# Four-layer graph network: the last layer's turned penalties read from PSUM by the score pass, and a new order of the steps

**Profiler page.** The page is one execution under the profiler, slowest core; times in us unless marked ns, Lnnn a source line. Parts: engine busy times, 40 slices in busy tenths (PEclk is TensorE's granted clock), DMA queues, the critical chain, the costliest instruction groups (busy, mean ns, idle before and its releaser), DMA issues.

```text
span 1906.5 us, 40140 instructions
## 1 busy us (share of the span) xinstructions
PE 1802.4 (95%) x13700; PEld 1685.0 (88%) x13700; DVE 1746.7 (92%) x4800; ACT 1597.8 (84%) x3720; POOL 1054.6 (55%) x1427
## 2 busy tenths in 40 slices
PE   4799999999999999999999999999999999999985
PEld 3789999999999999999999999999989999999974
DVE  4789999999999999999999999999999999999873
ACT  3678888889888889888889888889988888988865
POOL 3334556665556665555665455666545666555545
PEclk8899999999999999999999999999999999999997
DMA  5000111100111110111110111110111110011000
GB/s 193 1 1 1 45 46 45 45 15 32 46 45 46 45 34 13 45 45 45 46 40 7 46 45 45 45 46 5 42 46 45 45 45 28 19 45 46 12 12 23
DMA packets 53513, 72.57 MB, mean 38 GB/s; under 512 B 1728, under 2 KB 36544, under 8 KB 53312
## 3 DMA queue, kind: packets, MB, share of 16 engines
q1 hardware_dynamic: 53312, 70.00, 11.3%
HBM read 53.22 MB, written 16.78 MB: 37 GB/s over the span
## 4 chain that ended last, share of the span: by engine, by line
ACT 42%; DVE 40%; PE 11%; issue 6%; DMA 1%; POOL 1%; SPq 0%; POOLq 0%; DVEq 0%; ACTq 0%
DVE prob L478 11%; ACT prob L371 10%; ACT prob L367 7%; DVE ht_lo L488 5%; ACT tp L381 3%; PE ps L547 3%; DVE stats L464 3%; DVE stats L463 3%; ACT th L381 3%; PE ps L549 2%; PE ps L548 2%; ACT edge L364 2%; ACT ht_hi L347 2%; DVE prob L532 2%; ACT h L357 2%
## 5 line engine op out<-in xcount | busy, mean ns | idle before, releaser
L312 POOL TENSOR_TENSOR ht_lo<-h,ht_hi 128x256 fp32r<-128x256 f32 x384 | 342.8, 903 | 564.3 <-ACT ht_hi L354 529.9
L549 PE MATMUL ps<-ht_hi,pl 128*128 128x256 f32 x1536 | 433.3, 282 | 0.0
L371 ACT ACTIVATE prob<-prob,neg_max 128x512 f32<-128x512 f32 x384 | 309.2, 805 | 1.6 <-DVE neg_max L500 1.5
L500 DVE CUSTOM_DVE_ANT_0 prob<-prob,pen 128x512 f32<-128x512 f32 x384 | 298.5, 783 | 11.7 <-ACT prob L367 11.7
L549 PEld LDWEIGHTS ps<-ht_hi,pl 128*128 128x128 f32 x1536 | 291.3, 190 | 0.0
L478 DVE TENSOR_SCALAR prob<-xs,mean_var,rstd 128x256 f32<-128x256 f32 x512 | 284.5, 595 | 4.0 <-POOL rstd L308 4.0
L367 ACT ACTIVATE prob<-ps,h 128x512 f32<-128x512 f32 x384 | 276.6, 739 | 2.9 <-PE ps L607 1.5
L583 PE MATMUL ps<-ident,prob 128*128 128x128 f32 x1280 | 192.4, 277 | 50.2 <-DVE prob L478 47.2
L547 PE MATMUL ps<-wg_hi,ht_hi 128*128 128x258 f32 x768 | 234.1, 305 | 1.0 <-DVE ht_lo L488 1.0
L347 ACT ACTIVATE ht_hi<-ps 128x512 fp32r<-128x512 f32 x320 | 190.0, 604 | 53.7 <-PE ps L583 48.0
L583 PEld LDWEIGHTS ps<-ident,prob 128*128 128x128 f32 x1280 | 146.4, 142 | 88.1 <-issue 58.4
(11 more groups left out here) (91 smaller groups left out, 5810.6 us busy)
## 6 DMA issues: line engine op xcount, KB each, us to landing
prob<-adj SPq DMA_DIRECT2D x32, 1024.0 KB, 5.2
xs<-x SPq DMA_DIRECT2D x32, 512.0 KB, 3.7
out<-xs SPq DMA_DIRECT2D x32, 512.0 KB, 3.7
tprob<-L_gnn_a SPq DMA_DIRECT2D x2, 256.0 KB, 7.5
prob<-L_gnn_w_root SPq DMA_DIRECT2D x2, 256.0 KB, 8.1
prob<-L_gnn_w_rel SPq DMA_DIRECT2D x2, 256.0 KB, 7.4
tprob<-L_gnn_W SPq DMA_DIRECT2D x1, 256.0 KB, 4.4
h<-L_gnn_W SPq DMA_DIRECT2D x1, 256.0 KB, 8.8
```

Of the source, the lines that this page charges most:

```text
L312: pool.tensor_tensor(ht_lo[s][:, t, :], h[s][:, t, 0:D], ht_hi[s][:, t, 0:D].bitcast(F32), ALU.subtract).then_inc(whl_ready[s], 1)
L371: act.activation(prob[s][:, t, :], prob[s][:, t, :], ACT.Exp, scale=-1.0, bias=neg_max[s][:, t:t + 1], accum_out=row_sum[s][:, t:t + 1])\
L500: dve.tensor_tensor_reduce(prob[s][:, t, :], prob[s][:, t, :], penalties[s][:, t, :], -1.0, -LOWEST, ALU.add, ALU.min, neg_max[s][:, t:t + ...
L549: mm = pe.matmul(acc, ll, rh, start=False, stop=(j == len(pairs) - 1))
```

**Timings so far.**

| | before |
|---|---|
| time, median of 3 | 1905.39 us (1905.32 to 1905.4) |
| profiled execution: its time / its span | 1908.27 / 1906.5 us |
| TensorE matmul busy | 1802.4 us, 95% |
| VectorE busy | 1746.7 us, 92% |
| ScalarE busy | 1597.8 us, 84% |
| GpSimd busy | 1054.6 us, 55% |
| granted TensorE clock, mean | 0.987 |

**Task.**

```python
h = jnp.maximum(_layernorm(x), 0.0); x = x + gat0(h, adj)      # relu, softmax over axis 2
h = jnp.maximum(_layernorm(x), 0.0); x = x + gat1(h, adj)      # softmax over axis 2
h = jnp.maximum(_layernorm(x), 0.0); x = x + conv(conv(h))     # elu after each
h = jnp.maximum(_layernorm(x), 0.0); x = x + gat3(h, adj)
# gat3:
h = einsum('bnf,fo->bno', x, W); s1 = h @ a1; s2 = h @ a2
e = leaky_relu(s1[:, :, None] + s2[:, None, :], 0.2)
att = softmax(where(adj > 0, e, -9e15), axis=1)
return elu(einsum('bij,bjo->bio', att, h))
```

**Patch.** The copy step `pt` is gone. The `pp` steps stand in the last layer, after its last feature product was read (`wh_ready`); `qq` of layer 3 takes its penalties out of bank 1, and the second `pp` waits until the first two `qq` of that layer are done. The counts of `pt_ready` are adjusted to two fewer per graph. The plan of every engine is a new one, and the start times are 61.834 instead of 64.77 units apart. `pen1` stays, for layer 1.

```diff
+        def turned_penalties(s):
+            return ps[s][:, 1, :].bitcast(BF16).rearrange("p (j i) -> p j i", j=2)
...
-                elif what == "pt":
-                    if t == 0:
-                        act.wait_ge(q_ready[s], 12 * n + 8)
-                    act.wait_ge(pt_ps[s], 10 * n + 8 + t + 1)
-                    act.activation(pen1[s][:, 2 * t:2 * t + 2, :],
-                                   ps[s][:, 1, :].bitcast(BF16).rearrange("p (j i) -> p j i", j=2), ACT.Copy)\
-                        .then_inc(pt_ready[s], 1)
...
                 elif what == "qq":
-                    penalties = pen0 if i == 0 else pen1
+                    if i == 3:
+                        penalties = turned_penalties(s)[:, t % 2, :]
+                    else:
+                        penalties = (pen0 if i == 0 else pen1)[s][:, t, :]
                     if t == 0:
                         if i == 0:
                             dve.wait_ge(masks_ready[s], 3 * n + 1)
                         elif i == 1:
                             dve.wait_ge(masks_ready[s], 3 * n + 2)
-                        else:
-                            dve.wait_ge(pt_ready[s], 14 * n + 10)
+                    if i == 3:
+                        dve.wait_ge(pt_ps[s], 10 * n + 8 + t // 2 + 1)
                     dve.wait_ge(leaky_ready[s], 12 * n + 4 * g + t + 1)
-                    dve.tensor_tensor_reduce(prob[s][:, t, :], prob[s][:, t, :], penalties[s][:, t, :],
+                    dve.tensor_tensor_reduce(prob[s][:, t, :], prob[s][:, t, :], penalties,
                                              -1.0, -LOWEST, ALU.add, ALU.min, neg_max[s][:, t:t + 1])\
                         .then_inc(q_ready[s], 1)
...
                     elif i == 2:
-                        pe.wait_ge(pt_ready[s], 14 * n + 10)
+                        pe.wait_ge(pl_ready[s], 12 * n + 8)
...
                 elif what == "pp":
                     if t == 0:
                         pe.wait_ge(masks_ready[s], 3 * n + 1)
-                        pe.wait_ge(pl_ready[s], 12 * n + 8)
+                        pe.wait_ge(wh_ready[s], 12 * n + 12)
                     else:
-                        pe.wait_ge(pt_ready[s], 14 * n + 9)
+                        pe.wait_ge(q_ready[s], 12 * n + 10)
```

Of the plans, the lines of TensorE around `pp` (the other engines' plans are re-ordered in the same way):

```diff
-    99.467:pd:1:2 103.074:pp:0:0 103.942:pd:1:3 118.295:tn:2:0 125.672:pp:0:1 127.458:tn:2:1 130.905:wc:0:0
+    133.186:pd:1:2 135.266:pd:1:3 142.256:tn:2:0 146.836:tn:2:1 153.483:wc:0:0 153.994:wc:0:1 157.325:wc:0:2
...
-    207.305:vl:3:2 207.970:vl:3:3 210.290:ot:3:0 253.275:pd:3:0 255.018:pd:3:1 255.305:pd:3:2 257.317:pd:3:3
+    231.748:ot:3:0 233.691:pp:0:0 246.518:pp:0:1 271.988:pd:3:0 275.232:pd:3:1 277.382:pd:3:2 279.740:pd:3:3
```

More of the change, by code:

```diff
@@ L19 @@
 GAT_OF_LAYER = {0: 0, 1: 1, 3: 2}
[L24 to L28, removed]
@@ L29 @@
-DVE_PREPARE = [(16.34, 'g0', 0), (18.99, 'g1', 0), (32.50, 'g3', 0)]
-POOL_PREPARE = [(35.98, 'lo3', 0), (41.24, 'cl', 0), (41.26, 'cl', 1), (41.28, 'cl', 2), (41.30, 'cl', 3)]
-PE_PLAN = """
[L32 to L35, removed]
-    99.467:pd:1:2 103.074:pp:0:0 103.942:pd:1:3 118.295:tn:2:0 125.672:pp:0:1 127.458:tn:2:1 130.905:wc:0:0
-    131.995:wc:0:1 134.188:wc:0:2 135.798:wc:0:3 141.097:ag:0:0 143.170:ag:0:1 145.357:ag:0:2 146.614:ag:0:3
-    147.582:tn:3:0 152.497:wc:1:0 153.939:tn:3:1 160.020:wc:1:1 161.201:wc:1:2 166.111:wc:1:3 174.371:ag:1:0
-    176.364:ag:1:1 179.374:ag:1:2 181.741:ag:1:3 196.117:tn:4:0 199.345:tn:4:1 202.250:vl:3:0 204.798:vl:3:1
-    207.305:vl:3:2 207.970:vl:3:3 210.290:ot:3:0 253.275:pd:3:0 255.018:pd:3:1 255.305:pd:3:2 257.317:pd:3:3
+STARTS = [0.000, 61.834, 123.668, 185.502, 247.336, 309.170, 371.004, 432.838, 494.672, 556.506, 618.340,
+          680.174, 742.008, 803.842, 865.676, 927.510, 989.344, 1051.178, 1113.012, 1174.846, 1236.680,
+          1298.514, 1360.348, 1422.182, 1484.016, 1545.850, 1607.684, 1669.518, 1731.352, 1793.186,
+          1855.020, 1916.854]
@@ new lines @@
+PE_PREPARE = [(46.66, 'w1t', 0)]
+ACT_PREPARE = [(45.90, 'hi0', 0), (51.20, 'hi1', 0), (65.95, 'hi3', 0), (70.67, 'ch', 0), (70.69, 'ch', 1), (70.71, 'ch', 2), (70.73, 'ch', 3)]
+DVE_PREPARE = [(45.93, 'g0', 0), (53.30, 'g1', 0), (66.17, 'g3', 0)]
+POOL_PREPARE = [(70.66, 'lo3', 0), (71.46, 'cl', 0), (71.48, 'cl', 1), (71.50, 'cl', 2), (71.52, 'cl', 3)]
+PE_PLAN = """
+    47.942:tn:0:0 48.765:tn:0:1 52.457:vl:0:0 52.792:vl:0:1 55.315:vl:0:2 57.781:vl:0:3 61.427:ot:0:0
+    71.440:tr:0:0 74.998:tr:0:1 75.885:pd:0:0 77.605:tr:0:2 79.284:pd:0:1 83.797:tr:0:3 84.943:pd:0:2
+    88.883:pd:0:3 92.268:tn:1:0 96.830:tn:1:1 98.362:vl:1:0 100.020:vl:1:1 100.661:vl:1:2 102.178:vl:1:3
+    102.465:ot:1:0 107.086:tr:1:0 116.028:tr:1:1 119.092:pd:1:0 120.506:tr:1:2 130.555:pd:1:1 131.296:tr:1:3
+    133.186:pd:1:2 135.266:pd:1:3 142.256:tn:2:0 146.836:tn:2:1 153.483:wc:0:0 153.994:wc:0:1 157.325:wc:0:2
+    157.928:wc:0:3 160.478:ag:0:0 162.301:ag:0:1 164.278:ag:0:2 165.119:ag:0:3 166.029:tn:3:0 174.068:wc:1:0
+    176.315:tn:3:1 185.027:wc:1:1 193.676:wc:1:2 196.693:wc:1:3 200.356:ag:1:0 201.139:ag:1:1 203.046:ag:1:2
+    205.411:ag:1:3 219.516:tn:4:0 221.200:tn:4:1 224.698:vl:3:0 226.539:vl:3:1 227.671:vl:3:2 229.373:vl:3:3
+    231.748:ot:3:0 233.691:pp:0:0 246.518:pp:0:1 271.988:pd:3:0 275.232:pd:3:1 277.382:pd:3:2 279.740:pd:3:3
@@ L41 @@
 """
 ACT_PLAN = """
[L43 to L57, removed]
+    49.275:hi:0:0 50.243:hi:0:1 55.314:cp:0:0 55.469:wh:0:0 55.569:cp:0:1 56.605:wh:0:1 61.010:cp:0:2
@@ new lines @@
+    61.427:cp:0:3 66.894:pr:0:0 67.270:wh:0:2 67.817:pr:0:1 68.682:wh:0:3 70.142:ex:0:0 72.199:ex:0:1
+    72.392:tp:0:0 72.646:pr:0:2 73.334:pr:0:3 74.998:tp:0:1 75.171:ex:0:2 75.885:ro:0:0 77.606:tp:0:2
+    79.186:ex:0:3 79.814:ro:0:1 83.797:tp:0:3 87.974:ro:0:2 89.940:ro:0:3 94.008:hi:1:0 98.003:hi:1:1
+    98.362:cp:1:0 98.363:wh:1:0 100.360:cp:1:1 100.627:wh:1:1 100.661:cp:1:2 100.721:wh:1:2 102.465:cp:1:3
+    102.644:wh:1:3 102.670:pr:1:0 102.671:pr:1:1 103.523:pr:1:2 103.640:ex:1:0 110.880:tp:1:0 111.170:pr:1:3
@@ new lines @@
+    113.429:ex:1:1 117.468:tp:1:1 120.506:ex:1:2 124.545:ex:1:3 125.134:tp:1:2 131.332:tp:1:3 145.125:hi:2:0
+    150.507:hi:2:1 153.484:yh:0:0 155.527:yh:0:1 157.325:yh:0:2 159.558:yh:0:3 164.011:cn:0:0 164.346:ce:0:0
+    166.093:hi:3:0 169.361:cn:0:1 172.941:ce:0:1 179.111:hi:3:1 184.911:yh:1:0 191.227:yh:1:1 195.798:yh:1:2
+    197.963:yh:1:3 204.175:cn:1:0 206.296:ce:1:0 210.666:cn:1:1 212.153:ce:1:1 219.963:hi:4:0 223.748:hi:4:1
+    224.698:cp:3:0 226.539:cp:3:1 227.825:cp:3:2 229.373:cp:3:3 234.828:pr:3:0 240.289:pr:3:1 246.568:pr:3:2
@@ L58 @@
+    246.919:ex:3:0 250.803:pr:3:3 251.030:hp:3:0 256.745:ex:3:1 257.866:sc:3:0 258.581:hp:3:1 259.632:wh:3:0
+    261.146:ex:3:2 261.498:hp:3:2 262.430:sc:3:1 262.431:wh:3:1 262.899:sc:3:2 263.058:ex:3:3 264.089:wh:3:2
+    264.159:hp:3:3 264.951:sc:3:3 267.566:wh:3:3 274.120:on:3:0 274.236:ox:3:0 276.636:on:3:1 276.637:ox:3:1
+    277.382:on:3:2 278.252:ox:3:2 279.740:on:3:3 280.155:ox:3:3
 """
 DVE_PLAN = """
-    4.564:mk:0:0 5.047:mk:1:0 7.688:mk:2:0 11.299:st:0:0 11.309:av:0:0 11.938:st:0:1 13.192:av:0:1
@@ L61 @@
[L61 to L74, removed]
+    36.594:mk:0:0 38.709:mk:1:0 40.144:mk:2:0 40.319:st:0:0 40.846:av:0:0 42.672:st:0:1 44.704:av:0:1
+    45.268:nm:0:0 45.925:nm:0:1 50.166:lo:0:0 52.792:lo:0:1 66.894:qq:0:0 68.932:qq:0:1 73.053:iv:0:0
@@ new lines @@
+    73.779:iv:0:1 73.984:pl:0:0 75.171:qq:0:2 77.016:qq:0:3 77.605:pl:0:1 79.114:pl:0:2 79.236:iv:0:2
+    85.218:iv:0:3 88.032:pl:0:3 88.685:st:1:0 88.870:av:1:0 92.268:nm:1:0 92.497:st:1:1 92.903:av:1:1
+    94.008:lo:1:0 96.830:nm:1:1 98.315:lo:1:1 103.230:qq:1:0 107.704:iv:1:0 111.217:qq:1:1 115.177:pl:1:0
+    118.456:qq:1:2 120.506:pl:1:1 122.677:qq:1:3 123.244:iv:1:1 123.625:xo:1:0 124.732:iv:1:2 124.733:iv:1:3
+    125.134:pl:1:2 130.555:xo:1:1 131.343:pl:1:3 134.789:st:2:0 134.831:xo:1:2 135.110:av:2:0 138.494:xo:1:3
@@ new lines @@
+    140.014:st:2:1 140.525:nm:2:0 140.562:av:2:1 141.426:nm:2:1 150.547:lo:2:0 153.446:lo:2:1 154.433:yl:0:0
+    155.527:yl:0:1 158.830:yl:0:2 159.558:yl:0:3 160.991:dg:0:0 162.691:uu:0:0 163.324:dg:0:1 163.384:uu:0:1
+    164.278:dg:0:2 164.346:cx:0:0 165.531:uu:0:2 167.728:dg:0:3 168.473:uu:0:3 171.384:lo:3:0 174.024:cx:0:1
+    183.440:lo:3:1 190.188:yl:1:0 196.372:yl:1:1 197.213:yl:1:2 199.200:yl:1:3 202.483:uu:1:0 202.484:uu:1:1
+    207.455:uu:1:2 210.666:uu:1:3 210.987:cx:1:0 213.255:cx:1:1 213.340:st:3:0 215.506:av:3:0 216.395:st:3:1
@@ L75 @@
+    216.630:av:3:1 216.639:nm:3:0 218.479:nm:3:1 221.011:lo:4:0 225.210:lo:4:1 239.069:qq:3:0 243.180:qq:3:1
+    247.571:qq:3:2 254.635:iv:3:0 260.055:qq:3:3 261.623:iv:3:1 262.899:iv:3:2 264.951:iv:3:3 275.353:om:3:0
+    278.295:om:3:1 279.088:om:3:2 280.806:om:3:3
 """
 POOL_PLAN = """
-    13.056:rs:0:0 14.939:rs:0:1 36.813:wl:0:0 36.996:wl:0:1 37.714:wl:0:2 47.633:wl:0:3 53.537:ad:0:0
-    56.813:ad:0:1 60.116:ad:0:2 60.665:rs:1:0 61.708:ad:0:3 65.544:rs:1:1 75.738:wl:1:0 89.280:wl:1:1
```

(21 more changed lines are left out.)

**Forecast.** The prediction took TensorE to bound the kernel once its four slots are full; a third of its steady 33.6 us idle, about 11 us, and nothing for fill and drain gave 1905.4 - 11 = 1894 us, range 1872 to 1922 us.

**Outcome.** The kernel now needs 1.5% more time.

The changed kernel takes 1933.76 us (median of 4 runs, 1932.18 to 1937.61) against 1905.39 us: the ratio is 1.0149 (95% interval 1.0132 to 1.0167), 28.4 us slower.

The account below looks back on a forecast made before the run.

Parts of the forecast that it names:

- That TensorE, busy 98% of the time, bounds the kernel: Three stretches from 120 to 1800 us: TensorE busy 1646.4 of 1680 us, so gains cannot pass its 33.6 us idle there.
- The term for the new order, put at nothing, with VectorE's time 14 us less: VectorE's last-layer penalty passes: 128 x 0.11 = 14 us less by reading PSUM; nothing counted for the order shifting fill and drain.
- That less VectorE time is less total time, 11 us: Full-slot stretches: less coupling through VectorE, which feeds TensorE's normalised rows, brings a third of 33.6 us idle, about 11 us.
- That ScalarE's copy is off the path: ScalarE's 64 copies of 1.024 us, 65.5 us, make nobody wait in the trace, and ScalarE has room.
- 1024 turned blocks: TensorE's own work: the 1024 turned penalty blocks stay, moved from between layers 1 and 2 to the last layer.
- The strongest case for slower: Second penalty turn or late normalised block makes TensorE wait: 32 x 0.5 = 16 us, ending at 1921; slower overall 0.31.

**Why the prediction was wrong.**

The change was forecast to bring 11 us (1894 us, between 1872 and 1922) and cost 28.4 us (1933.76 us).

Pitch below is the time from one graph to the next with all four slots full; the cut of a GpSimd step is its shortening to 16 columns.

**The main cause.** The new order of the steps puts one of GpSimd's subtractions, the 1.29 us one that makes the rest of the last layer's probabilities, beside VectorE's passes over SBUF operands of other graphs: 3.4 us of overlap per graph where it was 1.7. Such a pass stands until GpSimd's instruction has ended: one score pass went from 0.68 to 1.32 us. Layer 0's score passes grew by 1.43 us per graph, the normalisations by 1.46 in all; layer 1's and layer 3's score passes shrank by 1.16. VectorE's busy time rose from 54.30 to 55.90 us per graph and the pitch from 56.64 to 57.83. With that one GpSimd step shortened to 16 of 512 columns, the changed kernel fell by 30.4 us to 1903.33 and the kernel before by only 2.8 us to 1902.08, so that the gap in time all but closed; of the gap in pitch 0.30 of 1.19 us stayed. No engine waited for the step's result in the full stretch. It is not the only collision: 0.80 us of the normalisations' growth lies in layer 3, beside the last layer's residual additions, and did not go with the cut.

**That TensorE, busy 98% of the time, bounds the kernel: wrong.** This was the step that hid the rest. Four more VectorE passes per graph, 1.64 us, in the kernel before cost 51.6 us, all of their own time. Busy TensorE time contains its waits. If the time by which its starts lie more than 30 ns further apart than the median of their form is taken off the pitch, an estimate of 53.5 us per graph is left both before and after (56.64 - 3.14 and 57.83 - 4.35). With GpSimd's two subtractions and three residual additions cut, the old order showed TensorE busy in 600.00 of 600 us and it did more matmuls in them than the uncut kernel (4650 against 4521). The Trainium skill warns of this reading (page "Perfetto Trace Analysis", section "Identifying the Most-Contended Engine": for the tensor engine "matmul busy %" is "not a good measure of how close you are to roofline", for VectorE the occupancy is); this case agrees, with VectorE at 96% as the engine that set the pitch.

**The term for the new order, put at nothing, with VectorE's time 14 us less: the failing term.** The prediction took 14 us off VectorE for the last layer's passes and let the new order change no pass of the others; measured, VectorE's busy time grew by 1.60 us per graph, 47 us in the whole run (1746.7 to 1793.7). The part that was reckoned came true: the pass with the PSUM operand took 676 ns, as estimated (674), and with the data path changed alone VectorE's busy time fell by 0.38 us per graph, 12 us. But the account covered the score passes of the last layer alone. The prediction did name GpSimd as what stretches a pass (to 1.22 us in the trace before), yet took the stretch as given, when it depends on what stands beside each pass, and the order changes that everywhere.

**That less VectorE time is less total time, 11 us: wrong on this side.** The data path alone (no copy, the penalties read from PSUM), in the old order, was not faster but 10 us slower (1913.21 us), with 12 us less VectorE work: VectorE waited 0.6 us per graph in front of a score pass for the turned penalties, which now are made one pair at a time in the bank that it reads. And in the kernel before, with the one subtraction cut, 0.56 us less VectorE time per graph lowered the pitch by only 0.13 us. In these runs more VectorE time costs in full and less brings little, which fits a kernel before that sits where VectorE's time and the other dependencies of its order meet.

**That ScalarE's copy is off the path: in the old order no run contradicts it.** 64 copies of 1.02 us went (ScalarE's busy time fell by 40 us), and neither kernel without them was faster. It does not hold of every order: with the copies put back into the new one, VectorE waited 1.0 us per graph for the ScalarE step behind a copy. The prediction's 1024 turned blocks are 512 transpositions in the trace, before and after; nothing rests on that count.

**The strongest case for slower** was half a microsecond per graph of waits on TensorE, 1921 us. Such waits exist: with the five GpSimd steps cut in both, so that VectorE's time per graph was equal (50.1 us), the changed kernel was still 16.3 us slower, 3 to 4 of it from the data path alone. They were not what the changed kernel mainly paid for: with the one GpSimd step shortened the rest of the gap was about 2 us. And VectorE, though it now waits 0.7 us per graph for the turned penalties, is idle for less time per graph than before, 1.93 against 2.34 us.

**What stays open.** The order was not measured cleanly by itself: the old data path in the new order took 1977.32 us, but with the copies at places where VectorE waits for the step behind them, 1.0 us per graph. How the waits of the order and the stretched passes add up is therefore known only at the two points above.

**What to carry to other kernels.**

Where VectorE and GpSimd both work from SBUF, a new order is also a new set of collisions (here 47 us more VectorE time from the same 4800 instructions): sum VectorE's time by layer or step before and after, and look at which GpSimd instruction stands beside the passes that grew. When two engines show over 95%, find out which one sets the pace by adding a little harmless work to one of them, since TensorE's busy time contained waits here. Work taken from the limiting engine was no gain here (12 us less VectorE work, 10 us slower): the others have to be able to follow, and no new wait for a producer may come with it.

**What the hardware showed that was not expected.**

- A VectorE score pass of 512 columns whose bfloat16 operand lies in PSUM took 679 ns alone, and 673 ns with a GpSimd instruction beside it; the same pass with that operand in SBUF took 681 ns undisturbed and 910 with one beside it.
- The normalisation, which has one tile and two per-row scalars as inputs, is stretched too (402 to 709 ns), while the row statistics over the same tile are not (417 and 414 ns).
- A 128 x 2 GpSimd instruction of 0.69 us beside a score pass did not stretch it: at 916.08 us before the change the pass took 0.68 us. Of the normalisations in that trace the 101 that had only such 128 x 2 instructions beside them took 401 ns in the mean, and those with none 402.
